# Attention values and output projection of a head pair: by halves of the queries instead of by heads

### What does this kernel compute?

```python
x = x + layernorm(attention(layernorm(x), Wq, Wk, Wv, Wo))
x = x + layernorm(ffn(layernorm(x), ...))

def attention(h, Wq, Wk, Wv, Wo):       # per batch, 8 heads, 2 query heads share one key/value head
    q, k, v = rope(h @ Wq), rope(h @ Wk), h @ Wv
    attn = softmax(where(causal, -inf, q @ k.T / sqrt(128)))
    out = attn @ v                      # "values"
    return concat_heads(out) @ Wo       # "out projection"
```

### What was edited?

The values of a pair are no longer computed head 0, then head 1. They are computed for both heads at once, first for query tiles 2 and 3 (which need all four key tiles), then for query tiles 0 and 1 (which need the first two). The bank o_ps then holds both heads x 256 queries, so the moving operand of a value matmul and the evictions into oT consist of two blocks. The output projection goes by the same halves. The first half waits for the pieces of units 0 to 3, the second for all; ScalarE's waits before it overwrites pT are set accordingly.

```diff
+HALF_TILE = (2, 0)
+HALF_PIECES = (PIECE0[4], PIECES)
...
+        def by_head(bank):
+            return bank[:].rearrange("p (h t) -> p h t", h=2)
+
+        def half_of(turned, part, k):
+            return turned[:, part, :, HALF_TILE[k] * P:(HALF_TILE[k] + 2) * P]
...
-            def values(b, p, h):
-                n = b * NH + 2 * p + h
+            def values(b, p, k):
+                n = b * NH + 2 * p + k
                 pair = b * NP + p
-                pe.wait_ge(pT_lo, (pair + 1) * PIECES - 1 + h)
+                first_tile = HALF_TILE[k]
+                pe.wait_ge(pT_lo, pair * PIECES + HALF_PIECES[k])
...
                 wait_if_any(pe, oT_lo, n)
-                for j in range(NT):
+                last_key = first_tile + 1
+                for j in range(last_key + 1):
+                    q0 = max(j - first_tile, 0) * P
                     for m, (a, c) in enumerate(PASSES):
-                        mm = pe.matmul(o_ps[:, j * P:T], v_s[:, a, j, p * D:(p + 1) * D], pT[:, c, h, j, j * P:T],
-                                       start=(j == 0 and m == 0), stop=(j == NT - 1 and m == 2))
+                        mm = pe.matmul(by_head(o_ps)[:, :, q0:2 * P], v_s[:, a, j, p * D:(p + 1) * D],
+                                       pT[:, c, :, j, first_tile * P + q0:(first_tile + 2) * P],
+                                       start=(j == 0 and m == 0), stop=(j == last_key and m == 2))
                 mm.then_inc(o_full, 1)
-            def out_projection(b, p, h):
+            def out_projection(b, p, k):
...
-                for i in range(NT):
-                    for m, (a, c) in enumerate(PASSES):
-                        mm = pe.matmul(y_ps[i // 2][:, (i % 2) * C:(i % 2 + 1) * C],
-                                       oT[:, a, h, i * P:(i + 1) * P], wo_s[:, c, 2 * p + h, :],
...
+                for i in range(HALF_TILE[k], HALF_TILE[k] + 2):
+                    for h in range(2):
+                        for m, (a, c) in enumerate(PASSES):
+                            mm = pe.matmul(y_ps[i // 2][:, (i % 2) * C:(i % 2 + 1) * C],
+                                           oT[:, a, h, i * P:(i + 1) * P], wo_s[:, c, 2 * p + h, :],
...
             def pT_high(b, p, u):
-                if u < 2:
-                    wait_if_any(act, o_full, (b * NP + p) * 2 - 1 + u)
+                if u in (0, 2):
+                    wait_if_any(act, o_full, (b * NP + p) * 2 - 1 + u // 2)
...
-                high_part(oT[:, HI, h, :], o_ps[:]).then_inc(oT_hi, 1)
+                high_part(half_of(oT, HI, k), by_head(o_ps)).then_inc(oT_hi, 1)
...
-                low_part(oT[:, LO, h, :], o_ps[:], oT[:, HI, h, :]).then_inc(oT_lo, 1)
+                low_part(half_of(oT, LO, k), by_head(o_ps), half_of(oT, HI, k)).then_inc(oT_lo, 1)
```

More of the change, by code:

```diff
@@ L366, in values @@
                 wait_if_any(pe, oT_lo, n)
-                for j in range(NT):
+                last_key = first_tile + 1
+                for j in range(last_key + 1):
+                    q0 = max(j - first_tile, 0) * P
                     for m, (a, c) in enumerate(PASSES):
-                        mm = pe.matmul(o_ps[:, j * P:T], v_s[:, a, j, p * D:(p + 1) * D], pT[:, c, h, j, j * P:T],
-                                       start=(j == 0 and m == 0), stop=(j == NT - 1 and m == 2))
+                        mm = pe.matmul(by_head(o_ps)[:, :, q0:2 * P], v_s[:, a, j, p * D:(p + 1) * D],
+                                       pT[:, c, :, j, first_tile * P + q0:(first_tile + 2) * P],
+                                       start=(j == 0 and m == 0), stop=(j == last_key and m == 2))
                 mm.then_inc(o_full, 1)
-            def out_projection(b, p, h):
-                n = b * NH + 2 * p + h
+            def out_projection(b, p, k):
+                n = b * NH + 2 * p + k
                 pe.wait_ge(oT_lo, n + 1)
-                if p == 0 and h == 0:
+                if p == 0 and k == 0:
                     wait_if_any(pe, yn_ready, b)
-                for i in range(NT):
-                    for m, (a, c) in enumerate(PASSES):
-                        mm = pe.matmul(y_ps[i // 2][:, (i % 2) * C:(i % 2 + 1) * C],
-                                       oT[:, a, h, i * P:(i + 1) * P], wo_s[:, c, 2 * p + h, :],
-                                       start=(p == 0 and h == 0 and m == 0 and i % 2 == 0),
-                                       stop=(p == NP - 1 and h == 1 and m == 2), skip_group_check=True)
+                for i in range(HALF_TILE[k], HALF_TILE[k] + 2):
[3 more added lines that the diff above has]
+                                           oT[:, a, h, i * P:(i + 1) * P], wo_s[:, c, 2 * p + h, :],
+                                           start=(p == 0 and h == 0 and m == 0 and i % 2 == 0),
+                                           stop=(p == NP - 1 and h == 1 and m == 2), skip_group_check=True)
                 mm.then_inc(y_full, 1)
@@ L520, in pT_high, with oT_high @@
                 hi.then_inc(pT_hi, 1)
-            def oT_high(b, p, h):
-                n = b * NH + 2 * p + h
+            def oT_high(b, p, k):
+                n = b * NH + 2 * p + k
                 act.wait_ge(o_full, n + 1)
                 wait_if_any(act, y_full, n - 1)
-                high_part(oT[:, HI, h, :], o_ps[:]).then_inc(oT_hi, 1)
+                high_part(half_of(oT, HI, k), by_head(o_ps)).then_inc(oT_hi, 1)
             def kq_high(pair, parity, j):
@@ L682, in pT_low, with oT_low @@
                              pT[:, HI, h, 0:i + 1, cols]).then_inc(pT_lo, 1)
-            def oT_low(b, p, h):
-                n = b * NH + 2 * p + h
+            def oT_low(b, p, k):
+                n = b * NH + 2 * p + k
                 dve.wait_ge(oT_hi, n + 1)
-                low_part(oT[:, LO, h, :], o_ps[:], oT[:, HI, h, :]).then_inc(oT_lo, 1)
+                low_part(half_of(oT, LO, k), by_head(o_ps), half_of(oT, HI, k)).then_inc(oT_lo, 1)
             def rotate(pair, j, parity, unit, bank):
```

### What does the profiler show before the change?

How to read it: one execution, slowest core, us unless ns; L and a number is a source line. 1 busy time by engine, 2 the same in 40 slices (tenths; PEclk the granted TensorE clock), 3 DMA queues, 4 the chain that set the end, 5 groups by cost and what they waited for, 6 DMA issues and landing times. The chain is left out here.

```text
span 2459.8 us, 46860 instructions
## 1 busy us (share of the span) xinstructions
PE 2258.8 (92%) x13826; PEld 1932.4 (79%) x13827; DVE 1474.5 (60%) x3521; ACT 1413.0 (57%) x3549; POOL 950.3 (39%) x953
## 2 busy tenths in 40 slices
PE   5789999999999999999999859699899999889897
PEld 4678888888888888888888747588788888777785
DVE  5457777767767777777776447333344444377666
ACT  4567777777777777777777533333355555333322
POOL 3234444444444444444443200666300000266663
PEclk9989999999999999999999879899999999999999
DMA  5632222222222222222222122644233333444552
GB/s 165 210 112 73 72 55 54 74 52 56 68 72 55 55 68 72 55 55 72 72 56 47 40 88 72 203 138 147 88 99 104 103 104 102 139 133 159 162 168 96
DMA packets 189094, 234.84 MB, mean 95 GB/s; under 512 B 20338, under 2 KB 149875, under 8 KB 189043
## 3 DMA queue, kind: packets, MB, share of 16 engines
q1 hardware_dynamic: 174450, 192.23, 27.3%
q0 software_dynamic: 14592, 41.96, 5.3%
HBM read 98.32 MB, written 85.46 MB: 75 GB/s over the span
## 5 line engine op out<-in xcount | busy, mean ns | idle before, releaser
L871 POOL TENSOR_TENSOR kq<-roped,kq 128x512 fp32r<-128x512 f32 x192 | 247.5, 1289 | 382.3 <-ACT kq L491 382.3
L985 PE MATMUL sh_h_ps<-sh_xT,shared_w_split 128*128 128x512 f32 x1536 | 383.2, 401 | 6.6 <-DVE sh_xT L1043 6.5
L865 POOL TENSOR_TENSOR roped<-rope_c,wq_in 128x512 f32<-128x512 f32 x192 | 247.8, 1291 | 277.5 <-DMA wq_in<-rope_s 210.7
L343 PE MATMUL s_ps<-kq 128*128 128x512 f32 (+3 forms) x1536 | 329.1, 337 | 27.5 <-POOL kq L871 27.5
L985 PEld LDWEIGHTS sh_h_ps<-sh_xT,shared_w_split 128*128 128x128 f32 x1536 | 288.1, 193 | 68.6 <-issue 6.9
L659 DVE TENSOR_TENSOR pT<-t_ps,pT 128x512 fp32r<-128x512 f32 (+3 forms) x512 | 230.5, 481 | 153.6 <-ACT pT L491 152.7
L498 ACT ACTIVATE probs<-s_ps,neg_max 128x512 f32<-128x512 f32 (+3 forms) x512 | 267.7, 532 | 85.0 <-DVE neg_max L665 82.4
L369 PEld LDWEIGHTS o_ps<-pT,v_split 128*128 128x128 f32 x1536 | 245.7, 190 | 53.3 <-DVE pT L659 17.6
L343 PEld LDWEIGHTS s_ps<-kq 128*128 128x128 f32 x1536 | 239.8, 193 | 52.6 <-issue 36.9
L369 PE MATMUL o_ps<-pT,v_split 128*128 128x512 f32 (+3 forms) x1536 | 270.0, 325 | 4.4 <-DVE pT L659 2.4
L507 ACT ACTIVATE probs<-probs,row_inv 128x512 f32<-128x512 f32 (+3 forms) x512 | 265.4, 559 | 2.3 <-DVE row_inv L673 1.9
(11 more groups left out here) (156 smaller groups left out, 3829.0 us busy)
## 6 DMA issues: line engine op xcount, KB each, us to landing
wq_in<-rope_s SPq DMA_DIRECT2D x384, 128.0 KB, 2.3
expert_rows<-filler SPq DMA_DIRECT2D x136, 128.0 KB, 1.9
e_x<-expert_rows SPq DMA_DIRECT2D x136, 128.0 KB, 2.0
expert_results<-e_y SPq DMA_DIRECT2D x136, 128.0 KB, 1.7
x_in<-_attn_hidden_states_dram SPq DMA_DIRECT2D x16, 512.0 KB, 4.0
x_res<-_attn_hidden_states_dram SPq DMA_DIRECT2D x16, 512.0 KB, 5.5
x<-yn SPq DMA_DIRECT2D x16, 512.0 KB, 3.5
xn<-wkv_in SPq DMA_DIRECT2D x16, 512.0 KB, 3.5
```

The lines of the kernel that those rows point to most:

```text
L343: pe.matmul(bank[:, c0:c0 + keys], kq[:, p % 2, 1 + h, a, i * P:(i + 1) * P], kq[:, p % 2, 0, c, 0:keys], start=(n == 0), stop=False)
L865: pool.tensor_tensor(roped[:, r, :], rope_c[:, r, :], rope_swapped[:, r, :], ALU.add).then_inc(rope_sum, 1)
L871: pool.tensor_tensor(kq[:, parity, j, LO, :], roped[:, r, :], kq[:, parity, j, HI, :].bitcast(F32), ALU.subtract).then_inc(kq_lo, 1)
L985: mm = pe.matmul(bank[:], w[:, a, k, m * P:(m + 1) * P], xT[:, c, k, :], start=(n == 0), stop=(n == 3 * KC - 1))
```

### How long did it take before?

| what | value |
| --- | --- |
| time, median of 3 runs | 2464.24 us (2463.09 to 2466.8) |
| the profiled execution: its time, and its span | 2461.43 us, 2459.8 us |
| TensorE (PE) busy, share of the span | 2258.8 us, 92% |
| TensorE weight load (PEld) busy | 1932.4 us, 79% |
| VectorE (DVE) busy | 1474.5 us, 60% |
| ScalarE (ACT) busy | 1413.0 us, 57% |
| values, L369, matmuls: number, busy, mean | 1536, 270.0 us, 325 ns |
| out projection, L382, matmuls: number, busy, mean | 1536, 211.8 us, 290 ns |

### Did it help?

Change in run time: +0.45%.

The changed kernel takes 2476.48 us (median of six runs, 2472.51 to 2483.39) beside 2466.52 us (2463.09 to 2466.94) for the kernel before: a ratio of 1.0045, 95% interval 1.0032 to 1.0058. The forecast was 2433 us.

A forecast was written before the change was run, and what follows sets the result against it. The prediction took TensorE to bound the attention phase. Per pair, -0.56 (values) - 0.35 (waits) + 0.4 (new wait) made -0.5 us, about -32 us over 64 pairs: 2433 us, range 2408 to 2456.

The forecast's parts named there:

- The step that failed: Before the second unit's transposes on TensorE: a new wait of 0.25 to 0.5 us per pair, taken as 0.4.
- its chain: Work leading to the pT that the second unit's transposes need; said to run from the scores before the second half.
- the slack of one pair (0.67): TensorE's slack behind pT before the second unit's transposes, read as 0.67 us, against a second half 0.9 us shorter.
- the values cost 0.56 less: Value matmuls of a pair, 24 becoming 18: 3.24 us instead of 3.80, or 0.56 us less per pair.
- the wait ahead of the first values, 0.35: First half no longer needs the last unit's pieces, so waits for VectorE's pT go: about 0.35 us more per pair.
- TensorE for the limit, at nine tenths busy: Attention phase: TensorE busy 9 tenths nearly throughout, so work leaving its queue counts unless a wait takes its place.
- The strongest way to slower: Two-block moving operand streams worse: 0.08 us on each of 18 matmuls, 92 us in all, near 2524 us; slower 0.07.

### Why was the prediction wrong?

The forecast was 2433 us, a gain of 32 us; the kernel became 10 us slower. The main cause: after the first of the two groups of values of a pair, TensorE can go on only as far as the next hand-over, the place where it needs what another engine writes. There it waits until ScalarE and VectorE have worked through a fixed run of their own, and that run starts when the first group ends. The change made the first group longer (1.98 to 2.45 us) and the second shorter (1.88 to 1.05 us). The second lies beside the run and its shortening is worth nothing; the first lies ahead of it and its lengthening counts in full. In the first and the fourth pair of a batch the hand-over is at the transposes of unit 1 (tile 3 of the second head of the pair that follows): from the end of the first group to there it is 6.02 us before and after in the first pair, and 6.14 us before and after in the fourth. In the second it is at the out projection, which waits for the layer norm of the output: 6.82 us before, 6.78 after. In the third it is at the transposes of unit 2, 9.48 us before, with a slack of 0.2 us, and 9.30 after. Taking one 512-wide and one 256-wide matmul out of the second group left a batch at 84.98 us (84.96 in the changed kernel) and each of its four pairs where it was; taking the same two out of the first group brought the batch to 83.57 us, 0.34 to 0.36 us less in each pair, and the kernel from 2476.48 to 2454.08 us.

Why the run starts there: the eviction of the first group to oT stands in the queues of ScalarE and VectorE ahead of work that does not need it. VectorE stood still 2.74 us in front of it in a first pair, and then worked without a gap until the pT for which TensorE waited. The Trainium skill states, in PSUM — Partial Sum Buffer, "Engine vs sequencer instructions", that the queues of these engines are strictly first in, first out. The trace agrees: the rotation that stood behind the eviction ran 2.7 us ahead of it as soon as it was put in front (814.22 and 816.95 us). With such work moved into the idle time, on both engines, the stretch of a first pair fell from 6.02 to 5.18 us and the form by halves took 2450.92 us; the form by heads with the same moves took 2463.9 us, for there TensorE's own work in the stretch is 5.83 us. The new form is the faster one once the run is short enough.

Point by point, in us per pair:

- The step that failed: the forecast gave back 0.4, as a new wait at the transposes of unit 1. It saw that its chain does not run through the second group, and then kept most of the 0.9 by which that group shrinks, because the slack of one pair (0.67) seemed to cover it. Measured, the waits took back 0.88, 0.85, 0.74 and 0.75 in the four pairs of a batch, beside 0.83 by which the second group shrank: all of it, or nearly so. A slack as large as the 0.67 lay ahead of these transposes in the second and third pair only. The first and the fourth already waited there, 0.19 and 0.31 (scores of unit 3 at 1.25 and 1.37, where 1.06 is their length), and the second and the third, past the slack, met the wait for the layer norm and the one ahead of the transposes of unit 2. The forecast also put the longer first group into the same sum as the shorter second, as if a microsecond in either counted the same.
- The forecast had the values cost 0.56 less. Right in direction: 1.98 + 1.88 = 3.86 became 2.45 + 1.05 = 3.50, which is 0.36 less. It priced a wide matmul by the distance between weight loads (1.26 us for six); the matmuls of the same two groups start 1.47 us apart.
- The forecast had the wait ahead of the first values, 0.35, go. The wait went, but the projection ahead of the values became only 0.10 to 0.16 shorter. The 0.36 us that the forecast had read were idle time of the weight loads, most of which the matmuls still running covered.
- The sum was then, in the first pair, -0.14 (projection) + 0.47 (first group) - 0.05 (scores of unit 2) - 0.83 (second group) + 0.88 (wait) = +0.33, beside 0.35 measured. The four pairs lost 0.35, 0.36, 0.19 and 0.19, or 1.09 per batch.
- The forecast took TensorE for the limit, at nine tenths busy, so that what leaves its queue counts unless a wait takes its place. Wrong as a premise for this place. TensorE was 97% busy before (335.11 of 344 us between 490 and 834 us), and yet it waited at a hand-over in every pair of a batch: 0.19 and 0.31 us at the transposes of unit 1 in the first and the fourth, 0.4 us for the layer norm in the second, and 0.3 us in the third and up to 0.9 us in the fourth for the rotated queries and keys of GpSimd. That was enough for the other engines to set the period.
- The strongest way to slower was to be a moving operand in two blocks that streams worse. That did not happen: two matmuls in two blocks, 512 and 256 wide, gave 0.34 to 0.35 us when left out, no more than one-block matmuls cost (1.47 / 6 = 0.245 for 512 wide, 1.43 / 12 = 0.12 for 256). The price of 0.08 us that the forecast put on it comes from no row.

One guess about the run was also wrong. Putting the scores of unit 2 ahead of the first group, with the row maximum and a normalisation ahead of the eviction, did not detach it: the stretch fell only from 6.02 to 5.36 us, the same for both forms, and the first group started 0.97 us later. The kernels took 2464.95 us by heads and 2486.2 us by halves.

What stays open: which operations of the two queues make the layer norm late in the second pair, and pT in the third, was not isolated; that the run of either starts at the end of the first group rests on the two kernels with matmuls left out.

### What carries over to other kernels?

When one engine's work is cut into two groups and another engine picks up after the first, ask which group lies ahead of the hand-over and which beside it: microseconds moved from the second to the first are a loss even if the total falls. Before a saving on a nearly full engine is booked, look for a stretch of it between two hand-overs in every repetition of the loop, not in one, and compare its own work there with the run of the other engines; here a wait of 0.2 us was the sign that the stretch was already full. The cheap remedy is in the other queues: work that does not need the hand-over belongs ahead of the instruction that waits for it, where that engine stands idle; in the second pair of a batch by heads the same moves cost 0.44 us.

### What did the runs show of the hardware?

In this kernel idle time of the weight loads was not idle time of the array: 0.36 us of it ahead of a group was worth 0.10 to 0.16 us in the start of the matmuls. Six 512-wide matmuls with 1.26 us from their first load to the first load of the next group take 1.47 us from their first matmul to the first of the next group, so a group is to be priced from matmul start to matmul start. A moving operand of two blocks of 256 elements, 2,048 elements apart, ran as fast as one block of 512: the records of these value matmuls are 398 ns long in the mean, and 416 ns in the kernel before. Where TensorE waited for VectorE's pT, it started 0.13 us after the end of that instruction.
